# A graph network on one core: edge positions on VectorE, earlier loads for the second part, layer norm in two parts

## What was changed

GpSimd's arithmetic on `loc` is removed; VectorE makes each position in one operation over 784 columns, early, before the histogram, and marks the padding in a small operation of its own. SyncE issues the loads of the second part's numbers and of features 1 and 2 behind the first two batches in place of behind all of them, and waits for the wrapped copies only ahead of the load that reads them. The layer norm runs in two parts of blocks (12 to 24, then 0 to 11), statistics follow each addition, ScalarE normalises the first part and half of the second as `Identity` with scale and bias, and each part has its own store.

```diff
 # SyncE
@@ load_numbers(0, 0); load_features(0, 0)   (inside: with sp.If(it < 1))
-            load_numbers(1, 1)
-            for p in range(1, F_AHEAD):
-                load_features(0, p)
+                    load_numbers(1, 1)
+                    for p in range(1, F_AHEAD):
+                        load_features(0, p)
...
-            sp.wait_ge(wrap_out, 32)
             with sp.Fori(0, TURNS) as it:
                 with sp.If(it < live_n):
                     for p in range(PARTS):
+                        if p == PARTS - F_AHEAD:
+                            sp.wait_ge(wrap_out, 32)
                         sp.wait_ge(gath7_done, part_n * PART_STEPS + AHEAD)
                         load_features(it, p + F_AHEAD)
...
+            full, cut = N // P, YPARTS[1].stop
+            sp.wait_ge(yA_set, 1)
+            sp.dma_start(out[cut * P:full * P, :]..., y[:, cut:full, :]).then_inc(s_out, 16)
+            sp.dma_start(out[full * P:N, :], y[0:N - full * P, full, :]).then_inc(s_out, 16)
+            sp.wait_ge(yA_set, 2)
             sp.wait_ge(y_set, 1)
-            sp.dma_start(out[0:full * P, :]..., y[:, 0:full, :]).then_inc(s_out, 16)
-            sp.dma_start(out[full * P:N, :], y[0:N - full * P, full, :]).then_inc(s_out, 16)
+            sp.dma_start(out[0:cut * P, :]..., y[:, 0:cut, :]).then_inc(s_out, 16)
 # GpSimd
-            pool.wait_ge(dve_seq, SHIFT_STEP)
-            for s, numbers in enumerate((lo_n, hi_n)):
-                pool.tensor_scalar(loc[:, :, s], numbers[:, :], 1.0, None, ALU.mult).then_inc(loc_seq, 1)
...
-            pool.wait_ge(hist_done, GROUPS + HIST_AHEAD)
-            for s, blocks in enumerate((lo_b, hi_b)):
-                pool.tensor_scalar(dead, blocks, float(-P), None, ALU.mult).then_inc(loc_seq, 1)
-                pool.tensor_tensor(loc[:, :, s], loc[:, :, s], dead, ALU.add).then_inc(loc_seq, 1)
-            pool.tensor_scalar(dead, hi_b, float(NB), float(-DEAD), ALU.is_equal, ALU.mult).then_inc(loc_seq, 1)
-            for s in range(2):
-                pool.tensor_tensor(loc[:, :, s], loc[:, :, s], dead, ALU.add).then_inc(loc_seq, 1)
 # VectorE
             dve.wait_ge(s_const, 16 * 7)
+            for s, (blocks, numbers_of) in enumerate(((lo_b, lo_n), (hi_b, hi_n))):
+                dve.scalar_tensor_tensor(loc[:, :, s], blocks, float(-P), numbers_of[:, :], ALU.mult, ALU.add).then_inc(loc_seq, 1)
+            dve.tensor_scalar(pad_row[:, :], part[:, 0:1], float(P - 1), float(-DEAD), ALU.is_equal, ALU.mult).then_inc(loc_seq, 1)
+            dve.wait_ge(loc_seq, 3)
+            dve.tensor_scalar(loc[P - 32:P, PAD_AT:COLS, :], loc[P - 32:P, PAD_AT:COLS, :], pad_row[P - 32:P, 0:1], None, ALU.add)
...
+            for k in range(YFIRST):                  # add four blocks, their bn_stats
+                add_and_measure(k)
+            variances(YPARTS[0])                     # bn_aggr, + 1e-5
+            add_and_measure(YFIRST)
+            factors(YPARTS[0], 1)                    # 1 / root, -mean / root
+            for k in range(YFIRST + 1, YSTEPS):
+                add_and_measure(k)
+            variances(YPARTS[1])
+            factors(YPARTS[1], 2)
+            for b in range(YSHARED):
                 last = dve.tensor_scalar(y[:, b, :], y[:, b, :], mv[:, b, 0:1], rstd[:, b:b + 1], ALU.subtract, ALU.mult)
 # ScalarE
-            act.activation(rstd[:, :], rstd[:, :], ACT.Sqrt).then_inc(std_set, 1)
+            for p, blocks in enumerate((range(NB)[YPARTS[0]], range(YSHARED, YPARTS[1].stop))):
+                act.wait_ge(var_set, p + 1)
+                act.activation(rstd[:, YPARTS[p]], rstd[:, YPARTS[p]], ACT.Sqrt).then_inc(std_set, 1)
+                act.wait_ge(factor_set, p + 1)
+                for b in blocks:
+                    last = act.activation(y[:, b, :], y[:, b, :], ACT.Identity, bias=shift[:, b:b + 1], scale=rstd[:, b:b + 1])
+                last.then_inc(yA_set, 1)
```

More of the change, by code:

```diff
@@ L82 @@
 F_AHEAD = 3
-assert F_AHEAD < PARTS
+assert F_AHEAD < PARTS and 2 * PART <= BATCH and (F_AHEAD - 1) * PART // 2 + PART_PAIRS <= PAIR_COLS
 NODE_BYTES = 4 * P
@@ L236, in build @@
         zeros = sb("zeros", [P, BUCKETS], F32)
-        dead = t_hi_words[:, 4 * COLS:5 * COLS]
+        PAD_AT = COLS - PADS
+        assert 0 < PADS < COLS
         zeros16 = zeros[:, :].bitcast(F16)[:, 0:BUCKETS]
@@ L243, in build @@
         beg_ab = sb("beg_ab", [P, NB], F32)
+        pad_row = sb("pad_row", [P, 1], F32)
         map_f = sb("map_f", [P, MAPQ + 1, 2], F32)
@@ L314, in build @@
         rstd = sb("rstd", [P, NB], F32)
+        shift = sb("shift", [P, NB], F32)
         s_const = sem("s_const")
@@ L433, in build @@
         std_set = sem("std_set")
+        factor_set = sem("factor_set")
+        yA_set = sem("yA_set")
         y_set = sem("y_set")
@@ L456, in build @@
         YSTEPS = -(-NB // 4)
+        YFIRST = YSTEPS // 2 + 1
+        YORDER = [*range(YSTEPS - YFIRST, YSTEPS), *range(YSTEPS - YFIRST)]
+        YPARTS = slice(4 * (YSTEPS - YFIRST), NB), slice(0, 4 * (YSTEPS - YFIRST))
+        YSHARED = YPARTS[1].stop // 2
         def xT_bank(n):
@@ L654, in _ @@
             sp.dma_start(xn, x.rearrange("(b p) f -> p b f", p=P)).then_inc(s_x, 16)
+            full, cut = N // P, YPARTS[1].stop
+            sp.wait_ge(yA_set, 1)
+            sp.dma_start(out[cut * P:full * P, :].rearrange("(b p) f -> p b f", p=P), y[:, cut:full, :]).then_inc(s_out, 16)
+            sp.dma_start(out[full * P:N, :], y[0:N - full * P, full, :]).then_inc(s_out, 16)
+            sp.wait_ge(yA_set, 2)
             sp.wait_ge(y_set, 1)
-            full = N // P
-            sp.dma_start(out[0:full * P, :].rearrange("(b p) f -> p b f", p=P), y[:, 0:full, :]).then_inc(s_out, 16)
-            sp.dma_start(out[full * P:N, :], y[0:N - full * P, full, :]).then_inc(s_out, 16)
-            sp.wait_ge(s_out, 32)
+            sp.dma_start(out[0:cut * P, :].rearrange("(b p) f -> p b f", p=P), y[:, 0:cut, :]).then_inc(s_out, 16)
+            sp.wait_ge(s_out, 48)
             sp.wait_ge(w_in, W_DMAS * DMA)
@@ L684, in _ @@
                                blank[:, 0:CHUNK, :].rearrange("p t f -> p (t f)")).then_inc(moved[h], 16)
-            pool.wait_ge(hist_done, GROUPS + HIST_AHEAD)
-            for s, blocks in enumerate((lo_b, hi_b)):
-                pool.wait_ge(loc_seq, 2 + 2 * s)
-                pool.tensor_scalar(dead, blocks, float(-P), None, ALU.mult).then_inc(loc_seq, 1)
-                pool.wait_ge(loc_seq, 3 + 2 * s)
-                pool.tensor_tensor(loc[:, :, s], loc[:, :, s], dead, ALU.add).then_inc(loc_seq, 1)
-            pool.wait_ge(loc_seq, 6)
-            pool.tensor_scalar(dead, hi_b, float(NB), float(-DEAD), ALU.is_equal, ALU.mult).then_inc(loc_seq, 1)
-            pool.wait_ge(loc_seq, 7)
-            for s in range(2):
-                pool.tensor_tensor(loc[:, :, s], loc[:, :, s], dead, ALU.add).then_inc(loc_seq, 1)
             pool.wait_ge(moved[0], 16)
@@ L811, in _ @@
             act.wait_ge(scef_ready, 1)
-            act.wait_ge(loc_seq, 9)
+            act.wait_ge(loc_seq, 4)
             with act.Fori(0, GTURNS) as it:
@@ L907, in _ @@
                    .then_inc(o_set, 1)
-            act.wait_ge(var_set, 1)
-            act.activation(rstd[:, :], rstd[:, :], ACT.Sqrt).then_inc(std_set, 1)
+            for p, blocks in enumerate((range(NB)[YPARTS[0]], range(YSHARED, YPARTS[1].stop))):
[5 more added lines that the diff above has]
+                last.then_inc(yA_set, 1)
         @block.vector
@@ L945, in _ @@
             dve.wait_ge(s_const, 16 * 7)
+            for s, (blocks, numbers_of) in enumerate(((lo_b, lo_n), (hi_b, hi_n))):
+                dve.scalar_tensor_tensor(loc[:, :, s], blocks, float(-P), numbers_of[:, :], ALU.mult, ALU.add).then_inc(loc_seq, 1)
+            dve.tensor_scalar(pad_row[:, :], part[:, 0:1], float(P - 1), float(-DEAD), ALU.is_equal, ALU.mult).then_inc(loc_seq, 1)
+            dve.wait_ge(loc_seq, 3)
+            dve.tensor_scalar(loc[P - 32:P, PAD_AT:COLS, :], loc[P - 32:P, PAD_AT:COLS, :], pad_row[P - 32:P, 0:1], None, ALU.add)\
+               .then_inc(loc_seq, 1)
             def by_run(t, group, width):
@@ L1325, in _, with mark, add_and_measure @@
                         dve.tensor_tensor(hT[:, part_n], hT[:, part_n], sums[:, part_n], ALU.add).then_inc(h_set, 1)
-            for n in range(YSTEPS):
+            marks = [0]
+            def mark(ins):
+                marks[0] += 1
+                ins.then_inc(y_seq, 1)
+            def add_and_measure(k):
+                n = YORDER[k]
                 b0, b1 = 4 * n, min(4 * n + 4, NB)
                 w = (b1 - b0) * D
[L1330 to L1343, removed]
@@ L1344, in _, with variances @@
-            dve.wait_ge(y_seq, YSTEPS + 2 * NB + 1)
-            for b in range(NB):
+                dve.wait_ge(y_ps, k + 1)
+                mark(dve.tensor_tensor(y[:, b0:b1, :].rearrange("p b f -> p (b f)"), sums[:, n * BANK:n * BANK + w],
```

(28 more changed lines are left out.)

## What the kernel has to compute

```python
s2, d2 = concatenate([src, dst]), concatenate([dst, src])
ef2 = concatenate([ef, ef], axis=0)
h_prev = x                                        # 3125 x 128
for l in range(3):
    e_in = concatenate([h_prev[s2], h_prev[d2], ef2], axis=-1)
    msg = leaky_relu(e_in @ We1[l]) @ We2[l]
    red = segment_sum(msg, d2, num_segments=3125)
    out = leaky_relu(concatenate([h_prev, red], axis=-1) @ Wn1[l]) @ Wn2[l]
    h_prev = out + h_prev
return layernorm(x + out, axis=-1)
```

## Baseline

| what | before |
|---|---|
| median of three runs | 3647.63 us (3646.92 to 3647.93) |
| profiled execution | 3644.37 us, span 3642.7 us |
| granted TensorE clock, mean | 0.832 |
| busy: TensorE / VectorE / ScalarE / GpSimd | 67% / 75% / 57% / 24% |
| 784 indirect DMAs, L705 | 810.7 us busy on GpSimd |
| first count on VectorE, L1019 | 61.55 to 76.98 us, 15.43 us |
| first key on VectorE, L943 | 0.98 us |
| normalising 25 blocks, L1346 | 6.5 us, begun at 3626.97 us |
| SyncE's issues for a batch (L597, L600) | about 2.1 us apart |

### Its profile

How to read it: one execution, slowest core, us unless ns; L and a number is a source line. 1 busy time by engine, 2 the same in 40 slices (tenths; PEclk the granted TensorE clock), 3 DMA queues, 4 the chain that set the end, 5 groups by cost and what they waited for, 6 DMA issues and landing times.

```text
span 3642.7 us, 80895 instructions
## 1 busy us (share of the span) xinstructions
PE 2428.6 (67%) x26763; PEld 2099.1 (58%) x26764; DVE 2716.1 (75%) x3420; ACT 2067.8 (57%) x4146; POOL 881.1 (24%) x880
## 2 busy tenths in 40 slices
PE   4000000000001699999999999999999999999996
PEld 3000000000000578888888688888888788888885
DVE  8856555545543689999999877777777777777775
ACT  5000000000000478888888688888888688888885
POOL 2777777777776200000000000000000100000000
PEclk6555555555555799999999999999999999999998
DMA  6111111111111577777777645555555355555553
GB/s 235 52 35 42 34 42 31 34 42 31 33 35 30 174 237 256 255 255 255 257 255 256 221 152 196 194 196 193 192 192 192 115 195 193 192 192 192 193 194 120
DMA packets 211475, 563.67 MB, mean 155 GB/s; under 512 B 43272, under 2 KB 106062, under 8 KB 211310
## 3 DMA queue, kind: packets, MB, share of 16 engines
q1 hardware_dynamic: 183886, 547.80, 44.0%
q0 software_dynamic: 27552, 15.37, 2.3%
HBM read 413.11 MB, written 150.16 MB: 155 GB/s over the span
## 4 chain that ended last, share of the span: by engine, by line
PE 48%; POOL 18%; DVE 15%; issue 15%; DMA 1%; ACT 1%; SPq 1%; another core or an unknown queue 1%; DVEq 1%; ACTq 0%; POOLq 0%
POOL records L705 17%; PE gath L1527 17%; PE sums L1589 13%; PE sums L1527 9%; PE gath L1520 4%; DVE big L1244 4%; DVE loop_buf L1264 3%; DVE loop_buf L1277 3%; PE sums L1520 2%; DVE gsel L1248 2%; PE sums L1614 1%; DVE table L1201 1%; DMA nums_d<-numT 1%; PE sums L1615 1%
## 5 line engine op out<-in xcount | busy, mean ns | idle before, releaser
L1244 DVE SCALAR_TENSOR_TENSOR big<-big 128x768 f32<-128x768 f32 (+1 forms) x957 | 908.1, 949 | 361.1 <-ACT big L886 329.8
L1527 PE MATMUL gath<-table,gsel 128*128 x7488 | 1074.4, 273 | 0.0
L1264 DVE TENSOR_TENSOR loop_buf<-big,loop_buf 128x768 f16<-128x768 f32 x936 | 889.4, 950 | 0.0
L705 POOL DMA_INDIRECT records<-rec,rowi x784 | 810.7, 1034 | 281.9 <-issue 259.0
L1589 PE MATMUL sums<-loop_buf 128*128 128x128 f16 x11232 | 781.2, 219 | 36.9 <-issue 36.5
L1527 PEld LDWEIGHTS gath<-table,gsel 128*128 128x128 f16 x7488 | 733.6, 98 | 84.2
L890 ACT ACTIVATE loop_buf<-big 128x768 f16<-128x768 f32 x936 | 781.4, 835 | 0.0
L1589 PEld LDWEIGHTS sums<-loop_buf 128*128 128x128 f16 x11232 | 648.6, 98 | 135.7 <-ACT sums L884 63.4
L886 ACT ACTIVATE big<-gath 128x512 f32<-128x512 f32 x936 | 559.0, 597 | 273.4 <-PE gath L1527 273.4
L1396 PE MATMUL sums<-table,fchunk 128*128 128x200 f16 x196 | 37.1, 366 | 943.4 <-issue 507.7
L1396 PEld LDWEIGHTS sums<-table,fchunk 128*128 128x128 f16 x196 | 24.8, 137 | 955.6 <-issue 953.3
(11 more groups left out here) (203 smaller groups left out, 1633.8 us busy)
## 6 DMA issues: line engine op xcount, KB each, us to landing
gsel<-gsel_d SPq DMA_DIRECT2D x208, 576.0 KB, 3.8
loop_buf<-ssel_d SPq DMA_DIRECT2D x208, 576.0 KB, 5.2
numb<-nums_d SPq DMA_DIRECT2D x106, 576.0 KB, 4.7
gsel_d<-gsel SPq DMA_DIRECT2D x104, 576.0 KB, 5.6
ssel_d<-loop_buf SPq DMA_DIRECT2D x104, 576.0 KB, 6.5
fchunk<-feat_d SPq DMA_DIRECT2D x630, 80.0 KB, 4.6
loop_buf<-rows_d SPq DMA_DIRECT2D x28, 896.0 KB
records<-rec,rowi POOLq DMA_INDIRECT x784
```

The source lines that it names most:

```text
L705: pool.indirect_dma_start(out=records[:, :], out_offset=bass.IndirectOffsetOnAxis(ap=rowi[:, h, g:g + 1].bitcast(U32), axis=0), in_=rec[:, ...
L1244: return dve.scalar_tensor_tensor(m, m, SLOPE, m, ALU.mult, ALU.max)
L1264: dve.tensor_tensor(m_lo[:, place, :], msg[:, place, :], m_hi[:, place, :], ALU.subtract)\
L1527: return pe.matmul(uv, gsel[:, h, (2 * tc + s) * P:(2 * tc + s + 1) * P], at[n], start=False, stop=n == 3, skip_group_check=True)
```

## Measured

Run time stayed within half a per cent, down by 0.41%.

Median of five runs: 3633.86 us (3632.56 to 3634.88), before 3647.93 us in the same series; ratio 0.9959, 95% interval 0.9946 to 0.9972. The profiled execution took 3633.86 us, against 3644.37 us before.

A forecast was written before the change was run, and what follows sets the result against it. Three stretches, each bound differently: head by VectorE before the scatter, middle by TensorE's wait and the batch queue, tail by statistics then store. Head -7.3, middle -1, tail -6.3: 14.5 us off, 3633 us, between 3628.5 and 3638.

The forecast's parts named there:

- its three stages, 7.3, 1 and 6.3 us: Predicted savings: head (up to the scatter) 7.3 us, middle (batches and first layer's start) 1 us, tail (layer norm, store) 6.3 us.
- The forecast of 7.8 us for the count: Head: without GpSimd's arithmetic, VectorE's 28 count operations take 7.6 us in place of 15.43; about 7.8 us come back.
- the step that the scatter passes its start on: Head: the first scatter, at 97.43 us, waits for VectorE, so whatever VectorE saves before it moves everything behind it.
- predicted 0.5 us lost: Head: VectorE's added position work, about 3 us in a gap of 2.4 us, loses 0.5 us.
- predicted 4 us to gain, 3 to pay, 1 left: Middle: TensorE's 3.06 us wait and slow restart give some 4 us; five loads ahead of batch 4's writes cost about 3.
- predicted 6.3 us: Tail: statistics between additions, ScalarE sharing the normalising and half of the store behind it save 6.3 us.
- 2.5 us for the work and 3.6 for the store: Tail: last block ready near 3631 in place of 3633.5 us; last store about 5.5 us, where the store took 9.10.
- a way to end slower: Scatter waits for something else, loads set batches back 7 us, table reloads at 1.28 us eat the tail: 3651; slower 0.02.

## Looking back

### Why the prediction was right, and which terms were off

The forecast was 14.5 us off, 3633 us (its three stages, 7.3, 1 and 6.3 us, add up to 14.6); the kernel took 3633.86 us, 14.1 us less than before, and with the loop counts asserted 10.9 us less in a second series whose runs of the kernel before were 3.6 us faster. Undone one at a time or read from the stage, the parts are worth 7.1 us (positions), 1.0 us (loads) and 4.9 us (layer norm), 13.0 us together, which lies between the two. That the forecast came within 1 us is in part luck: the parts fall 1.6 us short of its terms, and the time of the kernel before, from which it subtracts, moved by 3.6 us between the series.

**Main cause: GpSimd's arithmetic stretched VectorE's first count, and that count lies on the chain to the first scatter.** The count is 28 operations of VectorE, and the scatter GpSimd's 784 indirect DMAs behind it. The count fell from 15.43 to 7.65 us. Putting GpSimd's arithmetic back made it 15.44 us and the kernel 7.1 us slower; giving GpSimd the same operations with a result that nobody reads, while VectorE still made the positions, made it 15.57 us and the kernel 7.5 us slower. The forecast of 7.8 us for the count, read from one operation of 1.97 us among others 0.27 us apart, was right, and so was the step that the scatter passes its start on: from its first DMA to VectorE's first operation behind the last count it took 993 to 996 us in the traces of all six kernels, whether it began at 90.5 or 99.2 us. The Trainium skill (SBUF — State Buffer, section "Who interferes with whom") says that a VectorE instruction with two SBUF inputs contends with a GpSimd instruction that reads SBUF; the traces agree, with one operation of the count taking 1.97 us in place of 0.35.

**VectorE's new work: predicted 0.5 us lost, none found.** Making the positions was to take VectorE 3 us in a gap of 2.4. It took 2.5 us, and the first histogram operation came 3.82 us after ScalarE's first operation, with it, and 3.81 us in the kernel before and in the one with the positions put back on GpSimd. What did come later is the whole head, the first count by 0.9 to 1.7 us: the last constant, which ScalarE waits for, had landed at 8.95 us in the trace of before and at 9.8 to 10.4 us in the other five, the one with the positions put back among them. One execution of before doesn't tell whether that is its own chance. The late landing also left the new work room: VectorE still idled 0.43 us before that histogram operation, and with the constant at 8.95 us the work would, by an estimate from these rows, have made it some 0.2 us late.

**Early loads: predicted 4 us to gain, 3 to pay, 1 left.** The gain was to be a wait of TensorE for its third set of one-hot selections and the slow stretch behind it, the price five loads in the queue that writes the batches. With the loads put back behind the batches, TensorE waited 3.7 us for that selection and ran slowly behind it (up to 1.06 us for a group that takes 0.60), the batches took 66.7 us in place of 69.4, and the kernel was 1.0 us slower. In the traces the first layer is 4.1 us shorter with the early loads (796.2 to 792.1 us, kernel before against changed kernel) or 6.6 us (796.4 to 789.8, loads put back against not), and the batches are 3.4 and 2.7 us longer. The mechanism stands, on both sides; whether the rest is a gain at all, the spread of the runs leaves open.

**Layer norm: predicted 6.3 us, measured 4.9; this term was mis-sized.** Statistics between the additions, normalising shared with ScalarE and half of the store sent early were to save it; the forecast's own figures, 2.5 us for the work and 3.6 for the store, make 6.1. The mechanism was right, but the last block was ready 1.6 us earlier in the stage, not 2.5, and the last store took 5.9 us, not 5.5. The sum had no price for a block on ScalarE, and the row shows it dearer than on VectorE. The timeline of the changed kernel's tail:

```profile
3618.06 5.11 ACT L912 ACTIVATE big<-big,shift,rstd 128x128 f32<-128x128 f32 x13 [1.63 <-DVE shift L1369]
...
3622.00 0.17 DVE L1362 TENSOR_SCALAR rstd<-mv 128x12 f32<-128x12 f32 x1
3623.07 0.20 ACT L909 ACTIVATE rstd<-rstd 128x12 f32<-128x12 f32 x1
...
3623.77 2.42 ACT L912 ACTIVATE big<-big,shift,rstd 128x128 f32<-128x128 f32 x6 [0.50 <-DVE shift L1369]
3623.77 1.63 DVE L1384 TENSOR_SCALAR big<-big,mv,rstd 128x128 f32<-128x128 f32 x6
3626.21 0.40 SPq L671 DMA_DIRECT2D out<-big  x1
```

Thirteen blocks took ScalarE 5.11 us, 0.39 us each; VectorE made six in 1.63 us, 0.27 us each. So the second part's variances were ready at 3622.17 us and their root began at 3623.07 us, when ScalarE had finished the first part: 0.9 us. Then ScalarE needed 2.42 us for its half of the second part where VectorE had done with its own after 1.63: 0.8 us. A reload of ScalarE's tables between root and normalising, which the forecast named as a way to end slower, didn't come: the trace has one load of 1.28 us, ahead of the first root, while ScalarE had nothing else to do. The Trainium skill (ScalarE: Activation LUTs, section "What ACT_TABLE_LOAD costs") gives an operation of 128 columns with two per-partition operands an estimated 186 + 107 + 2 x 93 - 93 = 386 ns in a row of its like; the trace agrees with 393.

### What to carry to other kernels

Look at single operations, not at the mean of their group: one kind of operation that takes 0.35 us here and 1.97 us there, on an engine that waits for nothing, is waiting inside, and the row of the other engine at that moment tells for whom. An engine off the critical path can still cost time, if it works beside the one that is on it; moving its work onto the critical engine, into a gap, may be the cheaper way. And a load moved early into a queue that paces a stage is paid there, so price it at both places.

### What was not expected of the hardware

GpSimd's operations did not all hold VectorE alike. Beside one with two tensor inputs (784 columns, 1.9 us) one operation of the count lasted 1.95 to 2.03 us, about as long as the whole operation of GpSimd. Beside one with a single tensor input (2.17 or 2.85 us) only the first was stretched, to 1.0 us, and the next came every 0.27 us while GpSimd, by its recorded span, was still at it; and beside the first GpSimd operation of this kind, already under way when the count began (59.92 to 62.09 us in the trace of before), none was stretched. In that trace, the four of the first kind account for 6.5 us of the count's 7.8 us of loss. Two of the second kind account for 1.3: beside each, one operation of the count was followed by the next after 0.92 us in place of 0.27. The Trainium skill (SBUF — State Buffer, section "SBUF: two separate sides") has the first to come hold the shared pair for its whole instruction; these runs agree for the two-input operations and differ for the one-input ones, where the measurement decides.
